# The small stages between the attention blocks in four-tile chunks; the MLPs' second product channel-major

### What is the reference?

```python
def _ln(x, g, b):
    m = jnp.mean(x, -1, keepdims=True)
    v = jnp.var(x, -1, keepdims=True)
    return (x - m) * jax.lax.rsqrt(v + 1e-05) * g + b
...
    x_out = x + o @ li1_w + li1_b
    h = jax.nn.gelu(_ln(x_out, ln3_g, ln3_b) @ li2_w + li2_b, approximate=False)
    return x_out + h @ li3_w + li3_b
```

### What was edited?

The small stages are written anew, in chunks of four tiles (512 tokens), with several former blocks merged into one whose engines work on different chunks at a time:

- `normalized` replaces `load` + `normalize`: statistics, pow, scaling, turn and evacuation go chunk by chunk, and SP brings the parameters in the same block. At the start of the program x itself comes in four pieces.
- `int4_lora` rounds layer 0's weight and adds the product a b to it, so that the LoRA term costs no product later; the maximum over partitions goes over PE. It runs ahead of layer 0's self-attention.
- `project_ffn` merges layer 0's output projection, normalisation and feed-forward.
- `norms` merges layer 1's two normalisations with scale and shift. The doubled normalisation is done once with other constants (variance times 1 + eps, plus eps squared). Scale and shift (`affine`) move from DVE to POOL. PE's first instruction waits for all 19 loads.
- `mlp` merges an MLP: normalise, turn, first product (up), activation, second product (down), residual. The second product is now channel-major: the weights are stationary, 512 tokens of the hidden activations move, ACT takes the result out with its bias, PE turns the four tiles back, and DVE adds them to the residual. Sums of the residuals go to POOL, and in the second MLP the ternary rounding of the next MLP's weights goes beside it, with the sum over partitions on PE.
- `linear_tokens` has one bias product for each PSUM bank (up to 512 columns) instead of one for each tile.
- `normalize_context` is unrolled with three buffers, subtracts the mean on POOL and scales with one wide DVE instruction a batch.
- Layer 1's later parameters are loaded by SP during its self-attention (21 loads), layer 0's during `normalized` and `int4_lora`.

The core of the diff, with the new functions cut to their order of work (`layer_rstd` issues the pow of one chunk, `tiles4` and `cols4` are the slices of a chunk; `linear_tokens`, `normalize_context` and the calls in the layers are at its end):

```diff
+def layer_stats(dve, k, src, c, i, stats_done, aggr_done, var_ready, factor=1.0, eps=EPS):
+
+    for t in range(NC * c, NC * c + NC):
+        dve.bn_stats(k.stats[:, t, :], src[:, t, :]).then_inc(stats_done, 1)
+    for t in range(NC):
+        dve.wait_ge(stats_done, NC * i + t + 1)
+        dve.bn_aggr(k.mv[:, NC * c + t, :], k.stats[:, NC * c + t, :]).then_inc(aggr_done, 1)
+    dve.wait_ge(aggr_done, NC * i + NC)
+    dve.tensor_scalar(k.ve[:, tiles4(c)], k.mv[:, tiles4(c), 1], factor, eps, ALU.mult, ALU.add).then_inc(var_ready, 1)
+
+
+def layer_rstd(pool, k, c, i, var_ready, rstd_ready):
+    pool.wait_ge(var_ready, i + 1)
+    pool.tensor_tensor(k.rstd[:, tiles4(c)], k.ve[:, tiles4(c)], k.mhalf[:, tiles4(c)], ALU.pow).then_inc(rstd_ready, 1)
+
+
+def layer_norm(dve, k, src, dst, c, i, rstd_ready, normed):
+    dve.wait_ge(rstd_ready, i + 1)
+    for t in range(NC * c, NC * c + NC):
+        dve.tensor_scalar(dst[:, t, :], src[:, t, :], k.mv[:, t, 0:1], k.rstd[:, t:t + 1], ALU.subtract,
...
+def bring(sp, loaded, pairs):
+    for dst, src in pairs:
+        sp.dma_start(dst, src).then_inc(loaded, 16)
+    if pairs:
+        sp.wait_ge(loaded, 16 * len(pairs))
+
...
+def normalized(nc, k, src, xn, outs, loads=(), src_dram=None):
...
+        @block.sync
+        def _(sp):
+            if src_dram is not None:
+                for c in range(4):
+                    sp.dma_start(src[:, tiles4(c), :], src_dram[:, tiles4(c), :]).then_inc(src_in[c], 16)
+            bring(sp, loaded, loads)
...
+            stats(0)
+            stats(1)
+            norm(0)
+            stats(2)
+            norm(1)
+            stats(3)
+            norm(2)
+            norm(3)
...
+def int4_lora(nc, k, w, at, b, loads):
...
+            pe.wait_ge(loaded, 16 * len(loads))
+            pe.matmul(k.ps[:, 1, 0:C], at, b, start=True, stop=True).then_inc(lora, 1)
+            pe.wait_ge(dve_step, 1)
+            pe.transpose(k.ps[0:1, 0, 0:P], m[:], k.ident[:]).then_inc(turned, 1)
+            pe.wait_ge(dve_step, 2)
+            pe.matmul(k.ps[:, 2, 0:1], k.ones[:], mt[:], start=True, stop=True).then_inc(spread, 1)
...
+            dve.wait_ge(loaded, 16 * len(loads))
+            dve.tensor_reduce(m[:], w, AX_X, ALU.max, apply_absolute_value=True).then_inc(dve_step, 1)
+            dve.wait_ge(turned, 1)
+            dve.tensor_reduce(mt[:], k.ps[0:1, 0, 0:P], AX_X, ALU.max).then_inc(dve_step, 1)
+            dve.wait_ge(spread, 1)
+            dve.tensor_scalar(s[:], k.ps[:, 2, 0:1], 1.0 / 7.0, 0.0, ALU.mult, ALU.add).then_inc(dve_step, 1)
+            dve.wait_ge(dve_step, 3)
+            dve.reciprocal(r[:], s[:]).then_inc(dve_step, 1)
+            dve.wait_ge(dve_step, 4)
+            dve.tensor_scalar(w, w, r[:], rounder, ALU.mult, ALU.add).then_inc(dve_step, 1)
+            dve.wait_ge(dve_step, 5)
+            dve.tensor_scalar(w, w, rounder, 7.0, ALU.subtract, ALU.min).then_inc(dve_step, 1)
+            dve.wait_ge(dve_step, 6)
+            dve.tensor_scalar(w, w, -8.0, s[:], ALU.max, ALU.mult).then_inc(dve_step, 1)
+            dve.wait_ge(dve_step, 7)
+            dve.wait_ge(lora, 1)
+            dve.tensor_tensor(w, k.ps[:, 1, 0:C], w, ALU.add).then_inc(dve_step, 1)
...
+def project_ffn(nc, k, y, wp, bp, wf, bf, xn, xt):
+
+    order = [("y", 0), ("y", 1), ("y", 2), ("n", 0), ("y", 3), ("n", 1), ("n", 2), ("n", 3)]
...
+            for i, (kind, c) in enumerate(order):
+                src, w, bias = (y, wp, bp) if kind == "y" else (xn, wf, bf)
+                bank = k.ps[:, 2 + i % 3, :]
+                if i >= 2:
+                    pe.wait_ge(taken, i - 1)
+                if kind == "n":
+                    pe.wait_ge(normed, NC * c + NC)
+                for j in range(NC):
+                    ins = pe.transpose(k.ps[:, i % 2, P * j:P * j + P], src[:, NC * c + j, :], k.ident[:])
+                ins.then_inc(turned, 1)
+                if i >= 3:
+                    pe.wait_ge(added, i - 2)
+                pe.matmul(bank4(bank), k.ones[:], row4(bias), start=True, stop=False)
+                pe.wait_ge(taken, i + 1)
+                for t in range(NC * c, NC * c + NC):
+                    at = C * (t % NC)
+                    ins = pe.matmul(bank[:, at:at + C], xt[:, P * t:P * t + P], w, start=False, stop=(t % NC == NC - 1))
+                ins.then_inc(summed, 1)
...
+def norms(nc, k, src, twice, g_row, b_row, gb, x1, xn, outs, loads=()):
+
+    factor, eps = (1.0 + EPS, EPS * EPS) if twice else (1.0, EPS)
...
+            if loads:
+                pe.wait_ge(loaded, 16 * len(loads))
+            pe.matmul(k.ps[:, 7, 0:C], k.ones[:], g_row, start=True, stop=True)
+            pe.matmul(k.ps[:, 7, C:2 * C], k.ones[:], b_row, start=True, stop=True).then_inc(spread, 1)
...
+            act.wait_ge(spread, 1)
+            act.activation(gb[:], k.ps[:, 7, 0:2 * C], ACT.Copy).then_inc(copied, 1)
...
+            def affine(c):
+                g = gb[:, 0:C].rearrange("p (t c) -> p t c", t=1).broadcast_to([P, NC, C])
+                b = gb[:, C:2 * C].rearrange("p (t c) -> p t c", t=1).broadcast_to([P, NC, C])
+                o = x1[:, tiles4(c), :]
+                pool.wait_ge(first, NC * c + NC)
+                pool.tensor_tensor(o, o, g, ALU.mult).then_inc(scaled, 1)
+                pool.wait_ge(scaled, c + 1)
+                pool.tensor_tensor(o, o, b, ALU.add).then_inc(shifted, 1)
...
+            pool.wait_ge(copied, 1)
+            rstd("a", 0)
+            rstd("a", 1)
+            affine(0)
+            rstd("a", 2)
+            affine(1)
+            rstd("a", 3)
+            affine(2)
+            affine(3)
+            for c in range(4):
+                rstd("b", c)
...
+def mlp(nc, k, src, gb, w2, b2, w3, b3, func, xn, xt, big, out, add, sums=(), ternary=()):
...
+        plan = [("turn", 0), ("turn", 1), ("up", 0), ("turn", 2), ("up", 1), ("down", 0), ("turn", 3), ("up", 2),
+                ("back", 0), ("down", 1), ("up", 3), ("back", 1), ("down", 2), ("back", 2), ("down", 3), ("back", 3)]
...
+                elif kind == "up":
+                    pe.wait_ge(taken, c + 1)
...
+                    for j in range(4):
+                        if c:
+                            pe.wait_ge(hid_done, 4 * c + j - 3)
+                        pe.matmul(k.ps[:, 2 + j, :], w2[:, C * j:C * j + C], xt[:, cols4(c)], start=True,
+                                  stop=True).then_inc(hid_full, 1)
+                elif kind == "down":
+                    if c:
+                        pe.wait_ge(evacuated, c)
+                    pe.wait_ge(hid_done, 4 * c + 4)
+                    for j in range(4):
+                        ins = pe.matmul(k.ps[:, 6, :], w3[:, j, :], big[:, j, cols4(c)], start=(j == 0), stop=(j == 3))
+                    ins.then_inc(summed, 1)
+                else:
+                    pe.wait_ge(evacuated, c + 1)
+                    if c:
+                        pe.wait_ge(added, c)
+                    for t in range(NC * c, NC * c + NC):
+                        ins = pe.transpose(k.ps[:, 7, C * (t % NC):C * (t % NC) + C], xt[:, P * t:P * t + P], k.ident[:])
+                    ins.then_inc(back, 1)
...
+                    act.wait_ge(summed, c + 1)
+                    act.activation(xt[:, cols4(c)], k.ps[:, 6, :], ACT.Identity, bias=b3).then_inc(evacuated, 1)
...
+            if ternary:
+                for w, mw in zip(ternary, m):
+                    ternary_sums(dve, w, mw, made)
+            if sums:
+                dve.wait_ge(ready, first + len(sums))
+            for c in range(4):
+                if c == 3 and ternary:
+                    dve.wait_ge(totals, 1)
+                    for i, w in enumerate(ternary):
+                        ternary_round(dve, w, k.ps[:, 0, i:i + 1], s, r, 1.0 / (4 * C * C), i, made)
+                dve.wait_ge(back, c + 1)
+                dve.tensor_tensor(out[:, tiles4(c), :], bank4(k.ps[:, 7, :]), add[:, tiles4(c), :],
+                                  ALU.add).then_inc(added, 1)
+
...
+                bank = k.ps[:, g, 0:n * per]
+                if bias is not None:
+                    pe.matmul(bank.rearrange("p (t n) -> p t n", n=n), k.ones[:],
+                              bias.rearrange("p (a n) -> p a n", a=1).broadcast_to([1, per, n]), start=True, stop=False)
                 for i in range(per):
                     t = per * g + i
-                    o = k.ps[:, g % 4, n * i:n * i + n]
                     for j, (lhs, rhs) in enumerate(terms):
-                        ins = pe.matmul(o, lhs(t), rhs, start=(j == 0), stop=(bias is None and j == len(terms) - 1))
-                    if bias is not None:
-                        ins = pe.matmul(o, k.ones[:], bias, start=False, stop=True)
+                        ins = pe.matmul(bank[:, n * i:n * i + n], lhs(t), rhs, start=(bias is None and j == 0),
+                                        stop=(j == len(terms) - 1 and (bias is None or i == per - 1)))
...
```

(32 more changed lines are left out.)

582 lines of the change are left out of this document (336 added, 246 removed).

### Where does the old version spend its time?

How to read it: one execution, slowest core, us unless ns; L and a number is a source line. 1 busy time by engine, 2 the same in 40 slices (tenths; PEclk the granted TensorE clock), 3 DMA queues, 4 the chain that set the end, 5 groups by cost and what they waited for, 6 DMA issues and landing times. The chain is left out here.

```text
span 4247.5 us, 82153 instructions
## 1 busy us (share of the span) xinstructions
PE 3297.5 (78%) x33681; PEld 1686.4 (40%) x33681; DVE 2414.5 (57%) x3979; ACT 1809.0 (43%) x2196; POOL 1032.0 (24%) x703
## 2 busy tenths in 40 slices
PE   6975999998468734999999999865876599999821
PEld 4652333333356522444444444433553133333221
DVE  4544778785356443555555555412435477887766
ACT  2322767676023311444444444421210166776711
POOL 0001111110023211656655555511000211111000
PEclk9986999999589966999999999977877599999966
DMA  0003111110000012000000000000210311111000
GB/s 21 2 20 68 34 32 38 42 26 2 1 11 2 6 39 49 9 2 9 9 9 2 9 9 2 2 11 17 49 37 3 75 42 30 32 40 38 2 6 10
DMA packets 68388, 89.98 MB, mean 21 GB/s; under 512 B 37662, under 2 KB 48442, under 8 KB 68026
## 3 DMA queue, kind: packets, MB, share of 16 engines
q1 hardware_dynamic: 57978, 75.44, 8.0%
q10 hardware_dynamic: 10048, 9.41, 1.1%
HBM read 34.17 MB, written 4.33 MB: 9 GB/s over the span
## 5 line engine op out<-in xcount | busy, mean ns | idle before, releaser
L1599 DVE TENSOR_REDUCE mx<-ps 128x2 f32<-128x802 f32 (+1 forms) x1372 | 1027.7, 778 | 284.0 <-PE ps L1465 258.9
L1533 ACT ACTIVATE probs<-ps 128x1024 f32<-128x1024 f32 (+1 forms) x832 | 833.8, 1024 | 251.4 <-PE ps L1451 242.1
L1911 DVE TENSOR_REDUCE mx<-ps 128x3 f32<-128x1203 f32 (+1 forms) x352 | 483.1, 1372 | 477.9 <-PE ps L1807 477.9
L1959 POOL TENSOR_TENSOR sums<-sums,probs 128x2048 f32<-128x2048 f32 x128 | 579.2, 4525 | 141.9 <-ACT probs L1886 128.1
L1465 PE MATMUL ps<-kt,qs 48*128 48x401 bf16 x2048 | 469.7, 354 | 113.2 <-DVE mx L1599 76.3
L1483 PE MATMUL ps<-probs,v_cur 128*9 128x256 f32 x6656 | 525.5, 388 | 0.5 <-ACT probs L1533 0.5
L1886 ACT ACTIVATE probs<-ps 128x1024 f32<-128x1024 f32 x384 | 372.2, 1021 | 359.6 <-PE ps L1785 359.6
L1807 PE MATMUL ps<-kt,qt 32*128 32x401 f32 x2048 | 340.3, 556 | 46.6 <-DVE mx L1911 41.4
L1451 PE MATMUL ps<-qs,kt 50*128 50x256 bf16 (+1 forms) x3328 | 344.4, 280 | 1.8 <-ACT probs L1533 1.4
L1640 POOL CAST max_pieces<-negm 128x8 bf16<-128x8 f32 x64 | 12.3, 191 | 1111.0 <-DVE negm L1604 1111.0
L1465 PEld LDWEIGHTS ps<-kt,qs 48*128 48x128 bf16 x2048 | 134.3, 95 | 328.4 <-DVE mx L1599 254.1
(11 more groups left out here) (381 smaller groups left out, 4431.8 us busy)
## 6 DMA issues: line engine op xcount, KB each, us to landing
kt<-k SPq DMA_DIRECT2D x776, 50.0 KB
ctx_s<-in_ctx_t SPq DMA_DIRECT2D x16, 400.2 KB, 4.7
ctx_s<-ctx_norm_t SPq DMA_DIRECT2D x16, 400.2 KB, 5.6
qs<-q ACTq DMA_DIRECT2D x24, 192.0 KB
ctx_norm_t<-ctx_norm_t SPq DMA_DIRECT2D x8, 400.2 KB, 3.7
ctx_a<-in_ctx_t SPq DMA_DIRECT2D x8, 400.2 KB, 4.2
ctx_b<-in_ctx_t SPq DMA_DIRECT2D x8, 400.2 KB
ctx_tok<-in_ctx SPq DMA_DIRECT2D x8, 384.0 KB
```

Source lines behind the costliest of these rows:

```text
L1533: act.activation(pr[0:m, u % 3, :], pair[0:m].rearrange("p a n -> p (a n)"), ACT.Exp, scale=scale).then_inc(s_free, 1)
L1599: dve.tensor_reduce(mx[:, n % 2, i0:i0 + count], src, AX_X, ALU.max).then_inc(freed(step), 1)
L1911: dve.tensor_reduce(mx[:, n % 2, 3 * i0:3 * i0 + count], rbanks[:, 0:count, 0:CH], AX_X, ALU.max).then_inc(ring_free, 1)
L1959: pool.tensor_tensor(o, o, p, ALU.add).then_inc(added, 1)
```

### How fast was the old version?

| | |
|---|---|
| median of 3 runs | 4257.59 us (4252.06 to 4265.59) |
| profiled execution, its time | 4249.31 us |
| its span | 4247.5 us |
| mean granted TensorE clock | 0.887 of 2.4 GHz |
| busy: PE / DVE / ACT / POOL | 3297.5 / 2414.5 / 1809.0 / 1032.0 us |

### Faster or slower?

The edit saved 5.1% of the run time.

After: 4036.26 us, median of 4 runs (4024.12 to 4047.1); before, beside it: 4254.83 (4243.69 to 4265.59). The ratio is 0.9486, 95% [0.9442, 0.953]: faster. The profiled execution took 4026.08 us (span 4024.3) against 4249.3 (4247.5), 223.2 less; the sum of the prediction was 223.4. How far each block bears that out, the windows of the new trace say. Columns: stretch, its length, busy time (instructions) of each engine, granted clock of TensorE, DMA share, GB/s.

The account below looks back on a forecast made before the run. Small blocks were taken as bound by their own chains of steps, so overlap inside them wins. Terms summed to 223.4 us off 4249.3, giving 4026, plus 8.3 for the median: 4034; range 3998 to 4085, about 8 in 10.

Parts of the forecast that it names:

- the limit of 2 us: Sign to check in the new trace: the attention blocks stay within 2 us of their old lengths.
- Rival 4: Attention blocks pay: wide cross attention's clock settles low, some 450 us more at half clock, 4260 and over; chance 0.02.
- (a): Plain normalisations in chunks (5 places): 19 us saved; also the program's start, attention beginning at 23.6 instead of 29.2.
- (b): Layer 0's end (projection, feed-forward, LoRA): 92.2 us falls to 32 plus 0.6, saving 59.6.
- the lower bound of 26: Lower end of the range 26 to 44 us kept for layer 0's end.
- the all-fast price of 25: Layer 0's end if PE runs at the fast clock throughout: 25 us, against 43 all slow.
- (c): First norms block: waits 11.8 for 19 loads, then POOL is the bound; 57.3 us falls to 38.9, saving 18.4.
- (d): The three MLPs, PE-bound per chunk: 60.8 to 43.3 (saving 17.5) and 142.0 to 86.6 (saving 55.4).
- (e): Second norms block and context normalisation: 122.8 us falls to 91.4 (26.1 plus 65.3), saving 31.4.
- the round of three buffers: Context block: one buffer's load-to-store round takes 17.6 us for three batches, 5.9 a batch; 65 over eight batches.
- Rival 2: POOL bounds and is slower, affines and subtraction half as long again: +10 each norms block, +16 context, 4070; chance 0.11.
- (f): Biased products elsewhere: layer 2's output 22.5 to 17, saving 5.5; gate 16.1 to 8, saving 8.

Follow-up runs that it names:

- the repeat: The changed kernel timed once more with no edit: 4026.27 us, ratio 0.9452.

### Why was the prediction right, step by step?

- **Reading by blocks.** Blocks follow each other without overlap, so every term could be read off a stretch. The attention blocks moved by 2.7 us in sum, though layer 0's split one broke the limit of 2 us (+8) and layer 3's was 5 shorter; the repeat (742.5 and 742.4) and the lengths by granted clock put both down to the execution. Rival 4, a lasting loss in them, did not come.
- **(a)** The plain normalisations came out at 11.4 to 11.7 for 11.9. Attention starts at 25.2, not 23.6: 1.6 too optimistic.
- **(b)** 27.6 for 32.6 with its boundary, at a granted 0.81 (0.54 before). The clock was 0.50 for the first 10.2 us of the block and 1.00 from there on; in the other eleven traces with the change it was low for 3.4 us (6.8 in one) and the block took 25.0 to 26.0. So the step was 5.0 too pessimistic here and 6.6 or more there, at or below the lower bound of 26: the all-fast price of 25 was the right one. The block has 32 turns, not the 64 that the prediction counts (eight chunks of four). The Trainium skill (TensorE: Matmul & The Clock Gate, Part 4: PE-mode transpose), by which the prediction had this block near 43, is not tested by it, since most of PE's time here is bias and full products; what disagrees with that text is still, where transpositions alone ran as the clock rose.
- **(c)** 40.2 for 38.9. POOL was to be the busiest engine and is not: DVE is busy 23.0 us, POOL 18.1, partly because POOL's affines stretch DVE's scalings. This fits that an addition taken off POOL returned only 2 us, where the first theory of that run had 3. The wait for the loads was priced right (10.4 of 11.8 come back once nobody waits).
- **(d)** 42.1 and 83.9 for 43.3 and 86.6; chunk for chunk as written (3.60 up and down, turn back 0.60, evacuation 0.69). The terms that the prediction lists add to 41.2 and not to 40.5, so by its own working it was 1.9 too pessimistic for an MLP, not 1.2. The headline of the change is a small part of it: the working compared 6.2 with 4.0 a chunk, and undone it costs 6.6 us over three MLPs. In the kernel before, the same form would have replaced per-tile biases, and grouping these alone brings MLP 1's product from 25.0 to 20.4; the rest of (d) must be statistics, turns, "up" and "down" lying beside each other and the loads and quantisations that went beneath, which no run takes apart.
- **(e)** 94.9 for 91.4, and here the sum was nearer than the reasoning. 67.9 came for 65.3, but the round of three buffers, by which I had it, is not what paces the block (a fourth changes nothing): a store that stands ahead of a load on SP does. In the round itself sizes cancel: a store's issue took 0.45 to 0.50 for 1.6, POOL's two instructions 5.0 for 4.4, turns and evacuation 3.9 for 2.8. Rival 2 did not come as it was put: the affines' instructions took 1.26 to 1.32 for 1.2 and the subtraction 1.59 for 1.8. Its price was also twice what "half as long again" gives on these (4.8 and 7.3 us, not 10 and 16). What was slowed is the pow. The Trainium skill (SBUF — State Buffer, Who interferes with whom) has a two-input DVE instruction block POOL; the trace agrees: pow takes 3.31 instead of 2.43 beside the 1.02 us scaling. Its price of at most 8 us held. What I had not priced is the other direction: DVE's 13-element scalar step takes up to 1.61 instead of 0.17 beside POOL's subtraction, and DVE's scalings up to 1.42 instead of 0.34 beside POOL's affine.
- **(f)** The gate 8.2 for 8; layer 2's output 15.2 for 17, though the terms given for it (four times 1.7 + 0.6 + 4 x 0.42) add to 15.9. A small channel-major linear in layer 2 takes 6.7 where it took 4.7, which no step foresaw: its first 4.1 us ran at a granted 0.50, before the whole of it at 1.00.
- **The parts by experiment.** Grouped biases alone bring 31.2 of the 225.8 us (in the kernel before), the channel-major product 6.6, the context block 13.8 (both in the changed kernel). The rest, some 174, is a remainder and was not measured by itself: chunks instead of whole passes, loads and weight preparation that lie beside other work, 34 block boundaries fewer, the LoRA part folded into the weight. The traces size one piece: 14 blocks that do nothing but load take 62.7 us of the kernel before and are gone, and part of that wait stands again inside new blocks (10.4 us in the first norms block, by the run that removed it).

The errors of the steps nearly cancel: +5.0 in (b), +2.7 in MLPs 2 and 3, +1.8 in layer 2's output and +1.2 in MLP 1, against -3.5 in (e), -2.7 in the attention blocks, -2.0 in the small linear, -1.6 at the start and -1.3 in (c). The way of reckoning was right, block by block; that the sum agrees within 0.2 us is luck. The steps' own errors are 1 to 5 us, and the profiled execution of the same kernel once more took 4015.9 where the first took 4026.1.

### What carries over to other kernels?

Where an end is set by many small blocks in each of which no engine is half busy, price each block as a chain over chunks (first chunk through, then the busiest engine, then the tail) and ignore busy shares; that was good to 2 to 11% here in all blocks but two, layer 0's (15% off, 23% in most other traces) and one small linear, and both misses lie in the granted clock. Before blaming a number of buffers, read the issue order of the queue: a store that waits ahead of a load holds the load back however many buffers are free (a fourth gave nothing; the stores on another queue gave 9.7 us). Judge edits worth less than the spread of a large block in the run by the length of their own block.
